# Causal attention with a bias, one core of a Trainium2: tiles 4 to 7 of the attention weights turned partly by DMA in place of TensorE, and some of SyncE's loads moved

## The chip, the cores and the metric

One core of one Trainium2 chip runs the kernel. The metric is device time in microseconds of one execution. The kernel before has a median of 1879.38 us over 3 runs (1878.18 to 1883.01). The profiled execution is a fourth one.

## The reference

Two sequences x of 2048 x 512 (float32) go through one attention layer with 16 heads of 64, one shared key and value head, a bias of 16 x 2048 x 2048, a mask over keys, a causal mask and one null key and value:

```
xn  = layernorm(x, g_in)
q   = (xn @ Wq) * 64**-0.5            # 16 heads of 64
k,v = xn @ Wkv                        # one head, used by all
sim = q k^T + bias, null column first; causal and key mask set to -max
out = softmax(sim) @ [null_v; v]      # per head
y   = x + layernorm(out @ Wo, g_out)
```

## The kernel before

The 2048 queries are cut into 16 tiles of 128 (`QT`). Tile t has t + 1 blocks of 128 keys (causal). Within a tile there are 32 rows: 16 heads times 2 sequences (`STEPS` = 32), a row being the 128 queries of one head of one sequence. The rows of all tiles run in one stream of 512 rows, software-pipelined over the engines. A row's keys are taken in groups of up to four blocks (`GROUP`), and each group's product with V is one step; `steps` lists them. Tiles 0 to 3 have one step a row, tiles 4 to 7 two, tiles 8 to 11 three, tiles 12 to 15 four.

A row goes like this. TensorE makes the scores in pieces of 512 keys from two fp16 products (L833, L835, `scores`). VectorE adds the bias into the float32 buffer `ps` and takes the running minimum of the negated sum (L1345, `add_bias`). ScalarE takes the exponential in place, with the row sum (L996, `exp`). In tiles from `LIFT_FROM` = 8 on the subtracted maximum is first raised by a constant ("lifted", L993), so that the exponentials come out times 16384; in earlier tiles that factor is applied when the weights are cut into halves. `ps` has four row buffers (`ROWS`).

Then the weights must be turned (keys onto partitions) and cut into an fp16 high half and an fp16 low half. There are two ways:
- On TensorE: `turn_p` (L838) transposes each 128x128 block in float32 into a PSUM bank of `tp` (L845), ScalarE copies the high half to `pth` (L946, `p_high`), VectorE subtracts to get the low half in `ptl` (L1098, `p_low`).
- By DMA: GpSimd casts 512 columns of `ps` to the high half in `hl` (L674) and subtracts for the low half (L675, `split`), SyncE issues one DMA transpose of both halves, hl to `pt` (L516, `turn_row`). `hl` has three buffers, `pt` four.

`by_dma(row)` (L221) says which groups go the second way: none in tiles 0 to 7, the first group of four blocks in every row of tiles 8 to 15, and in tiles 12 to 15 also the second group in each fourth row. In `products_of` (L230) the groups of TensorE come first, those of the DMA last. `times_v` (L849) then makes three products with V per block (L869, L871, L873); for a turned row it waits for the landing of its transpose. The next `add_bias` into a ps buffer waits, where the row that had it is turned by DMA, for that row's split.

Each engine runs its own list of instructions, in order. At step s TensorE makes the transposes of step s + 3 (`AHEAD`), scores some rows ahead (`scores_ahead`), the products of step s, and a slice of the side work (projections of the next tile, the output of the last one), spread over the steps by `beside`. ScalarE issues a row's exp when its first step is at most s + 3 + `exp_ahead` (L260): 2 steps in tiles 0 to 7, 5 in tiles 8 to 11, 6 later. For tiles 4 to 7, with two steps a row, that puts the exp of row R at step 2R - 5.

GpSimd has in program order, per row r: `edge` (L592), which puts the causal mask into the diagonal block of a bias row a few rows ahead; the split of row r + 2 where there is one; the denominators and the normalising of eight rows back; once a tile, at r = 3, `rows_out` (L655), four operations on the output tile before last.

SyncE issues the loads and stores and, in the same list, the DMA transposes: for each head h of a tile the transposes of rows up to 2h - 5, then `load_bias` (L489). The bias buffer `bs` has four slots in tiles 0 to 7 and two of double size from tile 8 (`bias_slots`), and a load waits until the row that had the slot has its bias added (`biased`). At h = 3 SyncE loads x for the tile after next (`load_x`, L519), which waits until TensorE has turned the x that lies there. At h = 7 it stores the output of two tiles back and loads the residual.

Of the kernel before, what the change touches and what calls it, by code (L numbers as in the profile page):

```python
# [26 lines left out]
GROUP = 4  # L27
# [5 lines left out]
BODY = 8  # L33
LIFT_FROM = 8
TURN_FROM = 8
TWICE_FROM = 12
APART_FROM = 4
# [5 lines left out]
ROWS = 4  # L43
# [7 lines left out]
def cond_attention(nc, x, bias, cond, mask, g_in, null_bias, wq, wkv, wo, g_out, out):  # L51
    B, N, D = x.shape
    H = bias.shape[0]
# [9 lines left out]
    with ExitStack() as ctx:  # L63
# [157 lines left out]
        def by_dma(row):  # L221

            t = row // STEPS
            if t >= TWICE_FROM and row % ROWS == ROWS - 1:
                return [range(0, GROUP), range(GROUP, 2 * GROUP)]
            if t >= TURN_FROM:
                return [range(0, GROUP)]
            return []

# [26 lines left out]
        def edge_lead(t):  # L256

            return 10 if t < 4 else 6 if t < 8 else 4

        def exp_ahead(t):  # L260

            return {1: 2, 2: 2, 3: 5, 4: 6}[per_row(t)]

# [216 lines left out]
        def _(eng):  # L480
# [8 lines left out]
            def load_bias(t, it, k):  # L489

                L, S = (t + 1) * P, bias_slots(t)
                h = 4 * it + k
                if h < S:
                    if t > 0:

                        last = H - S + h if bias_slots(t - 1) == S else H - 1
                        eng.wait_ge(biased, added(STEPS * (t - 1) + B * last + B - 1))
                else:
                    eng.wait_ge(biased, added(STEPS * t + B * (h - S) + B - 1))
                eng.dma_start(bias_row(t, k, 0, L), bias[h, t * P:(t + 1) * P, 0:L]).then_inc(bias_in[k % S], 16)  # L500
# [29 lines left out]
            for t in range(QT):  # L530
                for h in range(H):

                    while waiting and waiting[0] <= STEPS * t + 2 * h - 5:
                        turn_row(waiting[1])
                        waiting = next(rows, None)
                    load_bias(t, h // 4, h % 4)
                    if h == 3 and t < QT - 2:
                        load_x(t + 2)
# [19 lines left out]
        def _(eng):  # L558
# [42 lines left out]
            def null_shifts(t, it):  # L601

                most = rowmin[:, it % 2, :, 3]
                if is_lifted(t):
                    eng.wait_ge(lifts, STEPS * (t - TURN_FROM) + BODY * (it + 1))
                    most = lifted[:, it % 2, :]
# [327 lines left out]
        def _(eng):  # L934
# [51 lines left out]
            def exp(row):  # L986
# [4 lines left out]
                if is_lifted(t):  # L991
                    most = lifted[:, r // BODY % 2, r % BODY:r % BODY + 1]
                    nc.scalar.activation(most, rowmin[:, r // BODY % 2, r % BODY, 3:4], ACT.Identity, bias=lift  # L993
                                         ).then_inc(lifts, 1)
                    eng.wait_ge(lifts, row - STEPS * TURN_FROM + 1)
                nc.scalar.activation(ps[:, row % ROWS, 0:(t + 1) * P], ps[:, row % ROWS, 0:(t + 1) * P], ACT.Exp,  # L996
# [454 lines left out]
```

## Time and profile before

| | |
|---|---|
| median of 3 runs | 1879.38 us (1878.18 to 1883.01) |
| the profiled execution | 1879.78 us, of it a span of 1878.0 us |
| mean granted TensorE clock | 0.979 of full speed |
| busy in the span | PE 1712.4 us (91%), DVE 1619.9 (86%), ACT 1378.6 (73%), POOL 942.6 (50%) |
| DMA | 260.35 MB moved, 288 transposes issued |

The span is from the first to the last instruction. PE is TensorE's matmuls, PEld its weight loads, DVE is VectorE, ACT ScalarE, POOL GpSimd, SP SyncE. Busy times are unions of instruction times; matmul ends are modelled, so PE's busy time is somewhat too high. A row that says "A <- B" means that A's engine was idle until B released it. A stretch is given from the start of the first exp of one tile to the first exp of the next, which is how the tiles are told apart here.

### The profile page before, as it was taken

Reading aid. Unit: us, or ns where it says so; the run is one execution under the profiler, and the core shown is the slowest. Engines: PE = TensorE matmul, PEld = TensorE weight load, DVE = VectorE, ACT = ScalarE, POOL = GpSimd, SP = SyncE. Lnnn points to the kernel's source line nnn. Section 1 sums busy time; section 2 is a strip of 40 time slices with the busy share of each in tenths; the row PEclk is TensorE's granted clock in tenths of the full one; section 3 lists DMA queues with packets and bytes.
Section 4 is the critical chain, followed back from the end, with each engine's and each line's share of the span. In section 5 each row is a group of like instructions: output and inputs, shape, how many; then the busy total and the mean of one; then the engine's idle time right before and its main releaser. Section 6 shows DMA issues by size and latency. Waiting matters only on the chain.

```text
span 1878.0 us, 59870 instructions
## 1 busy us (share of the span) xinstructions
PE 1712.4 (91%) x22806; PEld 1369.2 (73%) x22806; DVE 1619.9 (86%) x4313; ACT 1378.6 (73%) x2865; POOL 942.6 (50%) x1326
## 2 busy tenths in 40 slices
PE   3689998898989989999998999999999999999997
PEld 2578776677778777777776877876877777787774
DVE  7687887888888978888889899899899898989995
ACT  3587776676777767777777787787787787778784
POOL 3254433232322216677675665566576466557454
PEclk9799999999999999999999999999999999999999
DMA  4033333232322316878778768677677677667873
GB/s 142 28 92 86 86 94 91 72 103 73 114 78 95 108 55 142 184 180 177 169 172 178 161 163 189 150 173 193 165 176 202 161 159 190 165 167 185 187 165 74
DMA packets 358623, 260.35 MB, mean 139 GB/s; under 512 B 310017, under 2 KB 316673, under 8 KB 355330
## 3 DMA queue, kind: packets, MB, share of 16 engines
q1 hardware_dynamic: 356256, 247.78, 53.9%
q10 hardware_dynamic: 2082, 8.73, 2.2%
q8 instruction: 183, 3.00, 0.6%
q14 instruction: 102, 0.84, 0.2%
HBM read 164.18 MB, written 8.39 MB: 92 GB/s over the span
## 4 chain that ended last, share of the span: by engine, by line
PE 61%; DVE 19%; issue 9%; ACT 6%; DMA 3%; POOL 2%; DVEq 0%; POOLq 0%; SPq 0%; ACTq 0%
PE tp L752 16%; PE tp L845 13%; DVE ps L1345 8%; PE sp L833 7%; PE sp L835 6%; PE op L869 5%; PE op L873 4%; PE op L871 4%; DVE ptl L1098 4%; ACT ps L996 3%; PE tp L833 2%; PE tp L835 2%; DVE qa L1098 2%; ACT pth L946 2%; DMA pt<-hl 1%
## 5 line engine op out<-in xcount | busy, mean ns | idle before, releaser
L946 ACT ACTIVATE pth<-tp 128x512 f16<-128x512 f32 (+3 forms) x992 | 500.2, 511 | 250.0 <-PE tp L845 224.1
L1098 DVE SCALAR_TENSOR_TENSOR ptl<-tp,pth 128x512 f16<-128x512 f32 (+3 forms) x992 | 576.6, 582 | 9.1 <-ACT pth L946 7.6
L845 PE MATMUL tp<-ident,ps 128*128 128x128 f32 x3200 | 530.7, 279 | 29.7 <-ACT ps L996 25.5
L996 ACT ACTIVATE ps<-ps,lifted 128x1152 f32<-128x1152 f32 (+7 forms) x256 | 417.4, 1631 | 8.3
L869 PE MATMUL op<-v,pth 128*128 128x64 f16 x3200 | 381.9, 194 | 26.9 <-DVE ptl L1098 25.9
L845 PEld LDWEIGHTS tp<-ident,ps 128*128 128x128 f32 x3200 | 367.2, 142 | 46.6 <-DVE ptl L1098 20.8
L869 PEld LDWEIGHTS op<-v,pth 128*128 128x128 f16 x3200 | 298.1, 99 | 139.8 <-DVE ptl L1098 70.5
L1345 DVE CUSTOM_DVE_ANT_0 ps<-sp,bs,rowmin 128x512 f32<-128x512 f32 (+3 forms) x515 | 340.3, 661 | 64.3 <-PE sp L835 31.3
L873 PE MATMUL op<-v,ptl 128*128 128x64 f16 x3200 | 379.0, 193 | 0.0
L871 PE MATMUL op<-v,pth 128*128 128x64 f16 x3200 | 378.4, 193 | 0.0
L674 POOL CAST hl<-ps 128x512 f16<-128x512 f32 x288 | 176.7, 614 | 393.2 <-ACT ps L996 393.0
L833 PE MATMUL sp<-k,qa 128*128 128x512 f16 (+3 forms) x985 | 349.6, 355 | 24.3 <-DVE rowmin L1345 23.9
L1345 DVE CUSTOM_DVE_ANT_0 ps<-sp,bs,nsn 128x512 f32<-128x512 f32 (+3 forms) x470 | 323.7, 689 | 34.4 <-PE sp L835 17.8
L835 PE MATMUL sp<-k,qb 65*128 65x512 f16 (+3 forms) x985 | 351.3, 357 | 0.0
L675 POOL TENSOR_TENSOR hl<-ps,hl 128x512 f16<-128x512 f32 x288 | 334.5, 1161 | 23.6
L871 PEld LDWEIGHTS op<-v,pth 128*128 128x128 f16 x3200 | 291.8, 98 | 69.8 <-issue 1.8
L873 PEld LDWEIGHTS op<-v,ptl 128*128 128x128 f16 x3200 | 289.3, 98 | 0.0
L996 ACT ACTIVATE ps<-ps,rowmin 128x128 f32<-128x128 f32 (+7 forms) x256 | 197.1, 770 | 1.9 <-DVE rowmin L1345 1.9
L1345 DVE CUSTOM_DVE_ANT_0 ps<-tp,bs,rowmin 128x512 f32<-128x512 f32 (+3 forms) x253 | 155.3, 614 | 14.5 <-DVE rowmin L1345 8.0
L598 POOL TENSOR_SCALAR_AFFINE_SELECT bs<-bs 128x128 f32<-128x128 f32 x256 | 75.5, 298 | 166.8 <-DMA bs<-in_fside_16xSxS 166.1
L752 PE MATMUL tp<-woh,ath 128*128 128x256 f16 (+1 forms) x488 | 135.2, 277 | 16.8 <-DVE atl L1098 16.8
L752 PE MATMUL tp<-xth,wqh 128*128 128x256 f16 x512 | 143.2, 280 | 8.0 <-DVE wql L1098 6.8
(151 smaller groups left out, 3598.6 us busy)
## 6 DMA issues: line engine op xcount, KB each, us to landing
bs<-in_fside_16xSxS SPq DMA_DIRECT2D x16, 1024.0 KB, 5.6
bs<-in_fside_16xSxS SPq DMA_DIRECT2D x16, 960.0 KB, 5.5
bs<-in_fside_16xSxS SPq DMA_DIRECT2D x16, 896.0 KB, 4.8
bs<-in_fside_16xSxS SPq DMA_DIRECT2D x16, 832.0 KB, 5.2
bs<-in_fside_16xSxS SPq DMA_DIRECT2D x16, 768.0 KB, 4.7
bs<-in_fside_16xSxS SPq DMA_DIRECT2D x16, 704.0 KB, 4.9
bs<-in_fside_16xSxS SPq DMA_DIRECT2D x16, 640.0 KB, 4.6
bs<-in_fside_16xSxS SPq DMA_DIRECT2D x16, 576.0 KB, 4.8
```

The costliest lines, as they stand in the source:

```text
L675: nc.gpsimd.tensor_tensor(low, p, high, ALU.subtract).then_inc(split_ready, 1)
L752: ins = nc.tensor.matmul(dst, a, m, start=i == 0, stop=i == len(pairs) - 1, skip_group_check=True)
L833: nc.tensor.matmul(dst, qa[:, t % 2, h, b, :], k1[:, b, a:e], start=True, stop=False, skip_group_check=True)
L835: nc.tensor.matmul(dst, qb[0:DH + 1, t % 2, h, b, :], k2[0:DH + 1, b, a:e], start=False, stop=True, skip_group_check=True).then_inc(scores ...
L845: ins = nc.tensor.transpose(unit_bank(n)[:, i * P:(i + 1) * P], ps[:, row % ROWS, kb * P:(kb + 1) * P], ident[:, :])
L869: nc.tensor.matmul(dst, ph[:, a], v[:, kb, b, 0, :], start=at == 0 and i == 0, stop=False, skip_group_check=True)
L871: nc.tensor.matmul(dst, ph[:, a], v[:, kb, b, 1, :], start=False, stop=False, skip_group_check=True)
L873: ins = nc.tensor.matmul(dst, pl[:, a], v[:, kb, b, 0, :], start=False, stop=last and kb == keys(step)[-1], skip_group_check=True)
L946: return nc.scalar.activation(dst, src, ACT.Copy, scale=scale)
L996: nc.scalar.activation(ps[:, row % ROWS, 0:(t + 1) * P], ps[:, row % ROWS, 0:(t + 1) * P], ACT.Exp, bias=most, scale=-1.0, accum_out=rsum[ ...
L1098: return nc.vector.scalar_tensor_tensor(out=dst, in0=src, scalar=scale, in1=hi_half, op0=ALU.mult, op1=ALU.subtract)
L1345: nc.vector.tensor_tensor_reduce(ps[:, row % ROWS, a:e], piece_bank(q)[:, 0:e - a], bias_row(t, h, a, e), -1.0, least, ALU.add, ALU.min, r ...
```

## The change

It does four things. The group of four blocks is turned by DMA in every second row (rows 1 and 3 of each four) of tiles 4 and 5 and in three of four rows (1, 2 and 3) of tiles 6 and 7; tiles 8 to 15 stay as they are. Lifting begins at tile 4. The exp of tiles 4 to 7 goes two steps further ahead (4 in place of 2). On SyncE, in tiles 0 to 7 the transposes are issued up to row 2h - 9 ahead of head h's bias, x is loaded at head 5 in place of head 3, and the first bias of tile 8 (the ninth) waits for head 13 of tile 7 in place of head 15, since it lies over the slots of heads 12 and 13 only. The diff in full:

```diff
--- before.py
+++ after.py
@@ -31,9 +31,8 @@
 TP = 4
 SP = 2
 BODY = 8
-LIFT_FROM = 8
-TURN_FROM = 8
-TWICE_FROM = 12
+LIFT_FROM = 4
+TURNS_OF_FOUR = {0: 0, 4: 2, 6: 3, 8: 4, 12: 5}
 APART_FROM = 4
 APART, SPARE = TP - 1, TP
 WIDE_FROM = 8
@@ -221,11 +220,9 @@
         def by_dma(row):
 
             t = row // STEPS
-            if t >= TWICE_FROM and row % ROWS == ROWS - 1:
-                return [range(0, GROUP), range(GROUP, 2 * GROUP)]
-            if t >= TURN_FROM:
-                return [range(0, GROUP)]
-            return []
+            of_four = TURNS_OF_FOUR[max(e for e in TURNS_OF_FOUR if e <= t)]
+            place = (3, 1, 2, 0).index(row % 4)
+            return [range(GROUP * g, GROUP * (g + 1)) for g in range(2) if 4 * g + place < of_four]
 
         def products_of(row):
 
@@ -257,9 +254,13 @@
 
             return 10 if t < 4 else 6 if t < 8 else 4
 
+        def turn_lead(t, h):
+
+            return 9 if bias_slots(t) == 4 else 8 if h == 0 and bias_slots(t - 1) == 4 else 5
+
         def exp_ahead(t):
 
-            return {1: 2, 2: 2, 3: 5, 4: 6}[per_row(t)]
+            return {1: 2, 2: 4, 3: 5, 4: 6}[per_row(t)]
 
         def scores_ahead(t):
 
@@ -493,7 +494,7 @@
                 if h < S:
                     if t > 0:
 
-                        last = H - S + h if bias_slots(t - 1) == S else H - 1
+                        last = H - S + h if bias_slots(t - 1) == S else H - 4 + 2 * h + 1
                         eng.wait_ge(biased, added(STEPS * (t - 1) + B * last + B - 1))
                 else:
                     eng.wait_ge(biased, added(STEPS * t + B * (h - S) + B - 1))
@@ -530,11 +531,11 @@
             for t in range(QT):
                 for h in range(H):
 
-                    while waiting and waiting[0] <= STEPS * t + 2 * h - 5:
+                    while waiting and waiting[0] <= STEPS * t + 2 * h - turn_lead(t, h):
                         turn_row(waiting[1])
                         waiting = next(rows, None)
                     load_bias(t, h // 4, h % 4)
-                    if h == 3 and t < QT - 2:
+                    if h == (5 if bias_slots(t) == 4 else 3) and t < QT - 2:
                         load_x(t + 2)
                     if h == 7:
                         if t > 1:
@@ -602,7 +603,7 @@
 
                 most = rowmin[:, it % 2, :, 3]
                 if is_lifted(t):
-                    eng.wait_ge(lifts, STEPS * (t - TURN_FROM) + BODY * (it + 1))
+                    eng.wait_ge(lifts, STEPS * (t - LIFT_FROM) + BODY * (it + 1))
                     most = lifted[:, it % 2, :]
                 else:
                     eng.wait_ge(biased, added(STEPS * t + BODY * it + BODY - 1))
@@ -992,7 +993,7 @@
                     most = lifted[:, r // BODY % 2, r % BODY:r % BODY + 1]
                     nc.scalar.activation(most, rowmin[:, r // BODY % 2, r % BODY, 3:4], ACT.Identity, bias=lift
                                          ).then_inc(lifts, 1)
-                    eng.wait_ge(lifts, row - STEPS * TURN_FROM + 1)
+                    eng.wait_ge(lifts, row - STEPS * LIFT_FROM + 1)
                 nc.scalar.activation(ps[:, row % ROWS, 0:(t + 1) * P], ps[:, row % ROWS, 0:(t + 1) * P], ACT.Exp,
                                      bias=most, scale=-1.0, accum_out=rsum[:, t % 2, 0, r % B, r // B:r // B + 1]
                                      ).then_inc(exp_done, 1)
```

## Rows read from the trace of the kernel before

**Rows 1.** The page: busy us (share of span) of each engine; chain that ended last.
```profile
PE 1712.4 (91%) x22806; PEld 1369.2 (73%) x22806; DVE 1619.9 (86%) x4313; ACT 1378.6 (73%) x2865; POOL 942.6 (50%) x1326
...
PE 61%; DVE 19%; issue 9%; ACT 6%; DMA 3%; POOL 2%; DVEq 0%; POOLq 0%; SPq 0%; ACTq 0%
```

**Rows 2.** Stretches of tiles 4 to 9: length, engines' busy us, PEclk, DMA share, GB/s.
```profile
292.90:388.10 95.20, 82.28 (x1055) 67.68 (x1054) 77.62 (x238) 64.26 (x165) 28.93 (x51) 1.00 0.28 82
388.10:487.60 99.50, 89.21 (x1143) 74.22 (x1142) 84.12 (x238) 71.14 (x166) 27.74 (x49) 1.00 0.28 89
487.60:593.40 105.80, 98.36 (x1273) 80.51 (x1270) 92.57 (x236) 78.11 (x166) 28.19 (x49) 1.00 0.29 94
593.40:710.70 117.30, 109.26 (x1400) 88.14 (x1397) 102.72 (x241) 85.37 (x166) 26.18 (x46) 0.99 0.26 83
710.70:824.90 114.20, 105.04 (x1466) 83.94 (x1464) 98.47 (x295) 87.45 (x197) 79.88 (x107) 0.99 0.81 176
824.90:946.50 121.60, 113.14 (x1589) 90.99 (x1586) 107.74 (x300) 94.23 (x196) 82.00 (x109) 1.00 0.81 175
```

**Rows 3.** Groups, tiles 4 to 7: out<-in shapes xcount | busy us, mean ns | idle before.
```profile
L1098 DVE SCALAR_TENSOR_TENSOR ptl<-tp,pth 128x512 f16<-128x512 f32 x160 | 109.7, 686 | 0.0
...
L1345 DVE CUSTOM_DVE_ANT_0 ps<-sp,bs,nsn 128x512 f32<-128x512 f32 x129 | 96.0, 744 | 25.1 <-PE sp L835 15.9 <-issue 4.7 <-POOL pn L610 3.7
L946 ACT ACTIVATE pth<-tp 128x512 f16<-128x512 f32 x161 | 95.9, 596 | 80.3 <-PE tp L845 62.3 <-PE op L873 17.1
...
L996 ACT ACTIVATE ps<-ps,rowmin 128x1024 f32<-128x1024 f32 x32 | 36.5, 1142 | 0.0
```

**Rows 4.** Timeline in tile 7: start us, us, engine, line, operation.
```profile
651.64 0.42 PEld L845 LDWEIGHTS tp<-ident,ps 128*128 128x128 f32 x4
651.68 0.63 PE L845 MATMUL tp<-ident,ps 128*128 128x128 f32 x4
```

**Rows 5.** Tile lifted, whole span: duration ns min/median/max, first and last start us.
```profile
L993 ACT ACTIVATE lifted<-rowmin,powers x256: 283/286/311, 710.4 to 1845.8; 128x1 f32<-128x1 f32 x128
```

**Rows 6.** Tile hl, whole span: durations as in rows 5, and the landing.
```profile
L674 POOL CAST hl<-ps x288: 603/611/915, 712.3 to 1850.2; 128x512 f16<-128x512 f32 x144
L675 POOL TENSOR_TENSOR hl<-ps,hl x288: 1152/1160/1405, 713.0 to 1850.9; 128x512 f16<-128x512 f32 x144
...
DMA to landing us min/median/max: 3.0/3.2/9.0
```

**Rows 7.** Line 660, whole span: durations as in rows 5.
```profile
L660 POOL TENSOR_TENSOR y<-y,gout x30: 1266/1274/1285, 172.2 to 1857.2; 128x512 f32<-128x512 f32 x30
```

**Rows 8.** Waits, tiles 4 to 7: us in total, times, longest us.
```profile
PE tp L845 <- ACT ps L996: 15.3, 21, 1.7
...
PE tp L804 <- DVE atl L1098: 6.7, 8, 1.6
...
PE sp L833 <- DVE rowmin L1345: 4.3, 8, 2.4
```

**Rows 9.** Waits, tiles 8 and 9.
```profile
PE op L869 <- DVE ptl L1098: 6.2, 8, 0.9
...
PE sp L833 <- DVE rowmin L1345: 4.3, 6, 1.2
...
PE tp L804 <- DVE atl L1098: 2.7, 2, 1.5
...
PEld op L869 <- DMA pt<-hl: 1.7, 2, 1.4
```

**Rows 10.** Waits of SyncE's queue, tiles 4 to 7.
```profile
SPq L522 <- PE tp L771: 41.3, 4, 11.4
```

**Rows 11.** Timeline of VectorE at the first add of tile 8.
```profile
702.44 0.75 DVE L1345 CUSTOM_DVE_ANT_0 ps<-sp,bs,nsn 128x512 f32<-128x512 f32 x1 [3.65 <-POOL pn L610]
```

**Rows 12.** Line 1239 on x: first from 300 to 711 us, then from 711 us on.
```profile
L1239 DVE TENSOR_SCALAR xin<-xin,xst x8: 535/540/1361, 349.6 to 659.9; 128x512 f32<-128x512 f32 x8
...
L1239 DVE TENSOR_SCALAR xin<-xin,xst x12: 535/843/1475, 777.5 to 1461.2; 128x512 f32<-128x512 f32 x12
```

**Rows 13.** Line 1345 in tile 9: durations as in rows 5.
```profile
L1345 DVE CUSTOM_DVE_ANT_0 ps<-sp,bs,nsn x32: 735/743/752, 826.3 to 943.4; 128x512 f32<-128x512 f32 x32
```

## The prediction

> **What bounds the kernel now.** I read the busy totals first, then the stretches of single tiles, the groups of instructions there, and then the waits. Over the whole span TensorE is busy 91% and VectorE 86%, and the chain that ended last runs 61% through PE and 19% through DVE [rows 1]: PE leads, and DVE is linked to it row by row. The change works in tiles 4 to 7, which take 95.2, 99.5, 105.8 and 117.3 us, together 417.8 us [rows 2]. The reader should see there that PE and DVE nearly fill each stretch (tile 7: 109.3 and 102.7 of 117.3), while ACT has 85.4 and POOL only 26.2; and that tile 8, with one more block of keys, takes 114.2 us, less than tile 7. In tile 8 each row has four of its blocks turned by DMA, in tile 7 none. The price of that is also in the row: POOL 79.9 us and a DMA share of 0.81 in place of 0.26. So the trace of before contains the changed regime, one tile later.
>
> **What is removed.** Tiles 4 and 5 turn rows 1 and 3 of each four by DMA (16 rows a tile), tiles 6 and 7 rows 1, 2 and 3 (24 a tile): 80 rows. Each gives up one group of four TensorE transposes, its ACT high half and its DVE low half.
> - PE: the four weight loads of one such group take 0.42 us in a row, and since each transpose follows its load, that is what the group holds the array for, not the 0.63 us with the modelled ends [rows 4]. 80 x 0.42 = 33.6 us. The products with V stay: the same 12 per group, from another tile.
> - DVE: 80 low halves of 686 ns = 54.9 us [rows 3].
> - ACT: 80 high halves of 596 ns = 47.7 us [rows 3].
>
> **What is added.**
> - ACT: tiles 4 to 7 are now lifted, one more small ACTIVATE for each of 128 rows, 286 ns [rows 5]: 36.6 us. ACT ends 11.1 us lighter. It has over 27% of idle time in each tile [rows 2], so neither sign costs. If that cover were gone, 36.6 us would be the price.
> - POOL: a cast of 611 ns and a subtraction of 1,160 ns per turned row [rows 6]: 80 x 1.77 = 142 us. POOL rises from 111.0 us in four tiles [rows 2] to about 253 of some 380, that is 67%, where it is at 70% in tile 8. Hidden; without the cover the ps buffer would come free late, which is the slow rival below.
> - DMA: tile 8 has 0.81 x 114.2 = 92.5 us of DMA time, tile 7 0.26 x 117.3 = 30.5 us: 62 us for 32 transposes, about 1.9 us each. 80 of them add 152 us, so the share goes from 0.28 to about 0.7. Below tile 8's 0.81.
>
> For the four blocks in two halves (eight 128x128 blocks) the row shows 3.2 us from issue to landing [rows 6]. The Trainium skill (VectorE: DVE Perf Modes, The three transpose paths) gives a single 128x128 bf16 block 1309 ns by DMA against 390 ns on TensorE and advises TensorE where the result may go to PSUM. Taken one after the other by that page, eight blocks would be an estimated 10.5 us; the trace disagrees with its 3.2 us for all eight. What the page would make of the time stands with the slow rival.
>
> **The waits that are added or moved.** (1) exp runs two steps (one row) earlier in tiles 4 to 7, where PE waited 15.3 us for it, 21 times [rows 8]. A turned row must now go lift 0.29 [rows 5], exp 1.14 [rows 3], split 1.77 and transfer 3.2 [rows 6]: 6.4 us. By the program the exp of row R stands at step 2R-7 and the turned product at 2R+1: eight steps, four rows, 11.9 us at tile 4's pace and 14.7 at tile 7's. POOL puts four operations of 1.27 us ahead of a split once a tile [rows 7], 5.1 us: still 11.5. The longest landing seen is 9.0 us [rows 6]; both together would exceed it once a tile, by some 5 us, 20 us in four tiles as the far bound; the near bound is tiles 8 and 9, where PE's waits for pt are 1.7 us in 64 rows [rows 9]. I take 2 us, near the second, since that is the same code at the same lead in time.
> (2) The add into a ps row waits for the split of the row four before. The first add stands six steps behind that exp, 8.9 us at tile 4's pace, against at most 1.14 + 0.29 + 1.77 = 3.2 us: nothing, unless POOL is 5 us late.
> (3) On SP, each transpose waits for its split; behind it are the bias loads. The lead of nine rows makes it one whose row is done before the load's own wait for biased. The x load is moved past two bias loads: at head 3 it held SP 41.3 us in four goes until PE had turned x [rows 10]. Behind it stood bias loads only, with rows to spare; with transposes behind it, it would hold them, so the move earns nothing against before and avoids a cost. x is used rows later.
> (4) Tile 8's first bias loads after row 27 of tile 7, not row 31. DVE sits 3.65 us idle before its first add of tile 8 [rows 11], although the row names another releaser long done: it is the load. Bounds 0 and 3.65, worth more if PE was waiting too; I take 2, as PE has rows in stock.
>
> **The sum.** The three largest PE waits of tiles 4 to 7 are 26.3 us, 6.3% of 417.8 [rows 8]; those of tiles 8 and 9 are 13.2 of 235.8, 5.6% [rows 9]. Work without them: 391.5 - 33.6 = 357.9 us. With the old share of waits 382.0 (gain 35.8), with the share of tiles 8 and 9 379.1 (gain 38.7). I take 37.5, less 2 for late landings, plus 2 for the boundary: 37.5 us. A second way: tiles 8 to 9 grow by 7.4 us [rows 2] for a block. Going down from tile 8 and giving back 0.42 us for each row not turned: tile 7 110.2, tile 6 102.8, tile 5 98.8, tile 4 91.4, a gain of 14.6; but tile 8 has three groups and adds a row where tile 7 has two, so this is a floor. With the 11.5 us of the step from 6 to 7 in its place the same count gives 106.1, 94.6, 86.5 and 75.0, a gain of 55.6. The first way lies in the middle. From the profiled execution, 1879.78 us (span 1878.0, 1.8 us around it): 1879.8 - 37.5 = 1842.3. Against the median 1879.38 that is the same 37 us; I say **1842**.
>
> **The rivals.**
> *Partial.* PE's freed time comes back as waiting, because ACT's exp now sits in front of its high halves, or because DVE with its adds (744 ns each [rows 3]) has the pace. For it: PE and DVE are both near full. Against: DVE sheds 54.9 us, more than PE, and ACT sheds too. Price: the floor above, 14.6, up to 20 us gained: about 1862. 8%.
> *More.* The waits for exp go as well. The 15.3 us of [rows 8] on top of 33.6, plus 3.65: 52 us, about 1828. Against: other waits are late next, for ptl and for a scores bank, 6.2 and 4.3 us in tiles 8 and 9 [rows 9]. 6%.
> *Slower: the turned chain sets the pace.* Place: PE's product of a turned row waiting for pt, with four ps rows in the ring. If the chain takes C, a row can't be faster than C/4. With my tile times of some 87, 92, 96 and 106 us, C of 13 us gives a row 3.25 us, 104 us a tile, which loses 17 + 12 + 8 = 37 us: from there the gain is gone. With the 9.0 us landing in every row and 2 us of POOL queue, C is 14.2 us, 113.6 us a tile, 27 + 22 + 18 + 8 = 75 us lost: **1917**. For it: SP, POOL and one DMA queue are in series. Against: 6.4 us typical, and 1.7 us of waits in tiles 8 and 9. 4%. With the page's 10.5 us for a transfer (VectorE: DVE Perf Modes, of the Trainium skill) the chain would be an estimated 13.7 us, past that point; the landings in the rows speak against it.
> *DVE held by POOL.* Normalising rows took a median of 540 ns before tile 8 and of 843 after it for x, up to 1,475 [rows 12], so POOL can hold DVE. 16 such in four tiles at most 0.94 us more each is 15 us on DVE, inside what it sheds. The adds do not slow: 743 ns in tile 9 with POOL at 67%, 744 in tiles 4 to 7 [rows 3, 13]. The Trainium skill (SBUF — State Buffer, SBUF: two separate sides) says that DVE and GpSimd lock a shared port pair for a whole instruction, for DVE only in certain modes or with two SBUF inputs; by that rule the trace agrees, and the hot operations, with PSUM as one input, are free of it. It counts in the partial case.
> *It does not do what it says, or all is hidden:* under 5.6 us of effect. The row choice is plain in the code; 2%.
>
> **Numbers.** Forecast 80%; more 6%, partial 8%, no difference 2%, slower 4%. The range: at the low end 50 us gained, just short of the 52 and 55.6 worked out above, 1830; at the high end 22 us gained, midway between the first way less its landings (30) and the floor of 14.6, 1858. Partial, no difference, slower and most of more lie outside, 18 to 20%. A measurement of this kernel can tell about 0.3%, 5.6 us, from no change. Faster: 80 + 6 + 8 = 94%, less 1 for weak partials: 0.93; same 0.03; slower 0.04.
>
> **What would show it.** Tiles 4 to 7 near 87, 92, 96 and 106 us; 368 casts on hl in place of 288; PE's wait for exp in that stretch down to a few us; waits for pt under 5 us; DVE's 3.65 us gap gone; tiles 9 to 15 unchanged. Wrong if waits on pt or on the split stand at the top of PE's or DVE's list there, if the DMA landing median leaves 3.2 us by far, or if the PE idle time grows as its busy time falls.

## The result, and the profile after

The changed kernel takes 1860.66 us (median of 4 runs, 1858.96 to 1862.33) against 1879.76 us: a ratio of 0.9896, 95% interval 0.9879 to 0.9913. It is 19.1 us faster, where 37 were forecast; the time lies outside the range given, by less than 3 us. The direction was right, the size was off by a factor of two.

The page of the profile after, in three of its parts: the busy times, the chain by engine, and the group of the casts that begin each split.

```profile
PE 1678.7 (90%) x22486; PEld 1331.8 (72%) x22486; DVE 1580.8 (85%) x4233; ACT 1373.5 (74%) x2913; POOL 1075.6 (58%) x1470
...
PE 57%; DVE 21%; issue 9%; ACT 5%; DMA 3%; POOL 3%; DVEq 0%; SPq 0%; POOLq 0%; ACTq 0%
...
L675 POOL CAST hl<-ps 128x512 f16<-128x512 f32 x368 | 225.2, 612 | 518.7 <-ACT ps L997 517.7
```

The work went as counted: 368 casts, so 80 rows more; PE is busy 33.7 us less than in [rows 1], DVE 39 us, POOL 133 us more. The span shrank by 18.3 us only, although waits for exp and at the boundary to tile 8 went as well: the time in which PE is not busy grew from 165.6 to 181.0 us. So nearly half of what PE gave up came back as waiting.

To see where, I cut both traces at ScalarE's copy of the last attention output of a tile, which marks the progress of PE. (The first exp, used in [rows 2], now comes a row earlier, so it would move the marks.) The columns are those of [rows 2]. Tiles 4 to 7 before:

```profile
300.60:394.50 93.90, 80.97 (x1023) 66.66 (x1022) 76.69 (x233) 64.30 (x166) 27.35 (x48) 1.00 0.27 79
394.50:494.30 99.80, 89.65 (x1150) 74.49 (x1148) 84.56 (x236) 71.53 (x165) 27.59 (x48) 1.00 0.28 89
494.30:600.60 106.30, 98.89 (x1279) 81.09 (x1278) 93.20 (x236) 78.54 (x166) 27.97 (x48) 1.00 0.29 94
600.60:717.90 117.30, 109.15 (x1408) 87.81 (x1407) 102.75 (x245) 86.42 (x170) 29.42 (x50) 0.99 0.27 86
```

and after:

```profile
300.00:391.40 91.40, 75.54 (x954) 60.39 (x952) 68.70 (x218) 65.78 (x181) 55.41 (x81) 0.96 0.60 133
391.40:486.90 95.50, 83.19 (x1090) 67.77 (x1088) 77.80 (x221) 72.53 (x182) 55.48 (x78) 1.00 0.58 138
486.90:589.30 102.40, 89.44 (x1187) 70.43 (x1185) 81.76 (x213) 75.85 (x173) 68.40 (x93) 1.00 0.81 159
589.30:697.30 108.00, 99.88 (x1318) 77.55 (x1317) 90.34 (x221) 81.29 (x173) 68.09 (x92) 0.98 0.70 152
```

They gain 2.5, 4.3, 3.9 and 9.3 us, 20 together, where 8, 8, 10 and 11 were forecast. PE's busy time there fell by 30.6 us, and its idle time rose from 38.6 to 49.3 us. The DMA share, 0.58 to 0.81, is 0.68 over the four tiles, near the 0.7 that was worked out. Within tile 7 the last eight rows fell from 31.6 to 25.1 us, and the first eight from 28.6 to 28.4 us: hardly a gain there, with six of the eight rows turned. The first eight rows of the four tiles together gained 0.9 us. Behind the mark of tile 7 the kernel took 1163.0 us in place of 1160.7, so nothing was gained there.

The waits of tiles 4 to 7 after (us in total, times, longest us) answer to [rows 8]:

```profile
PE sp L834 <- DVE rowmin L1346: 20.9, 37, 1.1
...
DVE qa L1099 <- ACT qa L947: 18.9, 22, 1.3
...
ACT lifted L994 <- DVE rowmin L1346: 14.7, 25, 1.4
...
PE tp L805 <- DVE atl L1099: 10.9, 7, 2.5
...
PE tp L753 <- DVE atl L1099: 5.8, 8, 1.1
...
PE tp L753 <- DVE qa L1099: 5.3, 4, 1.6
...
PE op L870 <- DMA pt<-hl: 2.9, 3, 1.4
```

PE's wait for exp, 15.3 us before, is not in the list any more (0.9 us). In its place PE waits 20.9 us for a score bank, which VectorE's add gives back (4.3 before), and 22.0 us in three rows for VectorE's low half of a side unit (`tp` on `atl` or `qa`); before, the same three were 6.7, 4.1 and 0.3 us, 11.1 together. The turned chain, the slow rival of the prediction, is the last line: 2.9 us. And two engines wait for each other's early steps: ScalarE 14.7 us in front of exp for VectorE's add, VectorE 18.9 us for ScalarE's high half of the queries.

The gap at the boundary to tile 8 went as said. VectorE's adds there, the last of tile 7 and the first two of tile 8 (the third line waits only for its own row's minimum), without the gap of 3.65 us in [rows 11]:

```profile
679.65 0.73 DVE L1346 CUSTOM_DVE_ANT_0 ps<-sp,bs,rowmin 128x512 f32<-128x512 f32 x1
...
680.91 0.74 DVE L1346 CUSTOM_DVE_ANT_0 ps<-sp,bs,nsn 128x512 f32<-128x512 f32 x1
...
681.88 0.75 DVE L1346 CUSTOM_DVE_ANT_0 ps<-sp,bs,rowmin 128x512 f32<-128x512 f32 x1 [0.22 <-DVE rowmin L1346]
```

SyncE's queue no longer waits at the x load [rows 10]; it waits for splits, for `biased` and, a little, for the output rows:

```profile
SPq L517 <- POOL hl L676: 180.5, 71, 7.4
SPq L501 <- DVE rowmin L1346: 55.2, 39, 6.9
SPq L504 <- POOL y L664: 9.5, 4, 2.4
```

### The profile page after: what moved, and what is told of

The parts are those of the page before. It is cut to its first block, busy times and chain, and to the rows that moved or that the text cites. A ratio compares the mean times of both kernels' runs of the same rounds, so it can differ in the third digit from the quotient of the medians.

```text
span 1859.7 us, 59422 instructions
## 1 busy us (share of the span) xinstructions
PE 1678.7 (90%) x22486; PEld 1331.8 (72%) x22486; DVE 1580.8 (85%) x4233; ACT 1373.5 (74%) x2913; POOL 1075.6 (58%) x1470
## 4 chain that ended last, share of the span: by engine, by line
PE 57%; DVE 21%; issue 9%; ACT 5%; DMA 3%; POOL 3%; DVEq 0%; SPq 0%; POOLq 0%; ACTq 0%
PE tp L753 15%; PE tp L846 11%; DVE ps L1346 9%; PE sp L834 6%; PE sp L836 6%; PE op L870 5%; PE op L874 4%; PE op L872 4%; DVE ptl L1099 4%; DVE qa L1099 2%; DMA pt<-hl 2%; PE tp L836 2%; PE tp L834 2%; ACT ps L997 2%; ACT pth L947 1%
## 5 line engine op out<-in xcount | busy, mean ns | idle before, releaser
L947 ACT ACTIVATE pth<-tp 128x512 f16<-128x512 f32 (+3 forms) x912 | 450.1, 503 | 217.3 <-PE tp L846 209.0
L997 ACT ACTIVATE ps<-ps,lifted 128x640 f32<-128x640 f32 (+11 forms) x384 | 544.0, 1417 | 12.5
L1099 DVE SCALAR_TENSOR_TENSOR ptl<-tp,pth 128x512 f16<-128x512 f32 (+3 forms) x912 | 521.6, 572 | 10.7 <-ACT pth L947 9.2
L675 POOL CAST hl<-ps 128x512 f16<-128x512 f32 x368 | 225.2, 612 | 518.7 <-ACT ps L997 517.7
L846 PE MATMUL tp<-ident,ps 128*128 128x128 f32 x2880 | 480.1, 279 | 11.4 <-ACT ps L997 10.6
L676 POOL TENSOR_TENSOR hl<-ps,hl 128x512 f16<-128x512 f32 x368 | 427.5, 1162 | 30.4
L870 PE MATMUL op<-v,pth 128*128 128x64 f16 x2880 | 344.9, 194 | 25.7 <-DVE ptl L1099 24.7
L870 PEld LDWEIGHTS op<-v,pth 128*128 128x128 f16 x2880 | 267.8, 99 | 131.0 <-DVE ptl L1099 72.7
L872 PE MATMUL op<-v,pth 128*128 128x64 f16 x2880 | 341.6, 193 | 0.0
L872 PEld LDWEIGHTS op<-v,pth 128*128 128x128 f16 x2880 | 262.5, 98 | 59.0 <-issue 1.2
L870 PE MATMUL op<-v,pt 128*128 128x64 f16 x1472 | 168.6, 193 | 6.7 <-DMA pt<-hl 6.7
L870 PEld LDWEIGHTS op<-v,pt 128*128 128x128 f16 x1472 | 136.8, 98 | 51.2 <-DMA pt<-hl 11.2
L874 PE MATMUL op<-v,pt 128*128 128x64 f16 x1472 | 167.8, 193 | 0.0
L1346 DVE CUSTOM_DVE_ANT_0 ps<-tp,bs,rowmin 128x512 f32<-128x512 f32 (+3 forms) x253 | 155.3, 614 | 14.6 <-DVE rowmin L1346 8.0
L872 PE MATMUL op<-v,pt 128*128 128x64 f16 x1472 | 167.5, 193 | 0.0
```

Of the source, the lines that this page charges most:

```text
L676: nc.gpsimd.tensor_tensor(low, p, high, ALU.subtract).then_inc(split_ready, 1)
L846: ins = nc.tensor.transpose(unit_bank(n)[:, i * P:(i + 1) * P], ps[:, row % ROWS, kb * P:(kb + 1) * P], ident[:, :])
L870: nc.tensor.matmul(dst, ph[:, a], v[:, kb, b, 0, :], start=at == 0 and i == 0, stop=False, skip_group_check=True)
L872: nc.tensor.matmul(dst, ph[:, a], v[:, kb, b, 1, :], start=False, stop=False, skip_group_check=True)
L874: ins = nc.tensor.matmul(dst, pl[:, a], v[:, kb, b, 0, :], start=False, stop=last and kb == keys(step)[-1], skip_group_check=True)
L947: return nc.scalar.activation(dst, src, ACT.Copy, scale=scale)
```

## The experiments

Each was measured beside the kernel before on the same chip, several of them in one session; "gain" is the difference of the medians of that session, so gains of different sessions compare within about 2 us. There is a second reason for care with small differences. In all runs but those with `spread` or `two_sides` in their name the program from tile 8 on is the same, and in their traces it took between 1155.7 and 1164.3 us. So I also give the time of tiles 4 to 7 in the trace, between the marks used above: 417.3 us before, 397.3 in the change. Diffs are against the changed kernel, unless said.

**SyncE's part alone** (`sync_alone`).

```diff
-LIFT_FROM = 4
-TURNS_OF_FOUR = {0: 0, 4: 2, 6: 3, 8: 4, 12: 5}
+LIFT_FROM = 8
+TURNS_OF_FOUR = {0: 0, 8: 4, 12: 5}
...
-            return {1: 2, 2: 4, 3: 5, 4: 6}[per_row(t)]
+            return {1: 2, 2: 2, 3: 5, 4: 6}[per_row(t)]
```

> Only SyncE's part of the change (x load, order of loads, first bias of tile 8), nothing turned in tiles 4 to 7, no lifting there, exp as before. Theory A (the boundary from tile 7 to 8 is worth 5 to 7 us by itself and the turned rows gave only some 14 us): 1873 to 1875 us, gain all in the last quarter of tile 7. Theory B (the boundary gain needs the turned rows): within 2 us of 1879.8.

1873.61 us against 1878.73, ratio 0.9978 (0.9967 to 0.9990): gain 5.1. Theory A holds by its time, but not by its place. The last eight rows of tile 7 did fall from 31.6 to 27.9 us with no other edit (before, 3.4 us of them were at the granted clock of 0.50, here none). But tiles 4 to 7 take 415.5 us, only 1.8 less than before; the rest of what this trace gains lies ahead of tile 4 and behind tile 7.

**Nothing turned** (`no_turns`): the second `TURNS_OF_FOUR` line only, lifting and exp as in the change.

> The whole change with nothing turned in tiles 4 to 7: lifting from tile 4, exp two steps earlier and SyncE's part stay. Theory A (exp earlier and lifting put ACT's wait for DVE's adds in front of its high halves, which costs in itself): slower than sync_alone by 3 to 8 us, and PE still waits for score banks more than before. Theory B (exp earlier removes PE's waits for exp, the banks bind only when PE is lighter): faster than sync_alone by 3 to 10 us.

1870.12 us, ratio 0.9960 (0.9947 to 0.9973): gain 8.6. By elimination the 80 turned rows are worth 19.1 - 8.6 = 10.5 us. Theory B, at the lower end. Tiles 4 to 7 take 411.6 us, so there the turned rows are worth 14.3. Against this run PE is busy 31.7 us less in the change and idle 17.4 us more. Two of its waits here:

```profile
PE tp L805 <- DVE atl L1099: 9.5, 7, 2.3
PE sp L834 <- DVE rowmin L1346: 9.4, 22, 0.9
```

So with the turned rows the wait for a score bank grows from 9.4 to 20.9 us, the three for a side unit from 16.1 to 22.0 together, and 2.9 us for pt are new.

**Nothing turned, nothing lifted** (`no_lift`): as above, with `LIFT_FROM = 8`.

> The change with nothing turned and nothing lifted in tiles 4 to 7: only exp earlier and SyncE's part. Theory A (lifting costs nothing beside other work): within 2 us of no_turns, 1870. Theory B (its 37 us on ACT come partly through): 1862 to 1867 us.

1867.62 us against 1878.37: gain 10.8. So the earlier exp is worth some 5.6 us over `sync_alone`, and lifting costs 2.1; in tiles 4 to 7 (409.2 us) it is 6.3 and 2.4. The time falls between the two theories.

**The change without lifting** (`turned_no_lift`): `LIFT_FROM = 8`; it leaves the factor of 16384 out of the turned rows' weights.

> The change without lifting in tiles 4 to 7: leaves the factor of the turned rows out of their weights, all else as in the change. Theory A (with PE lighter, ACT's extra 37 us are on the path): 1852 to 1857 us. Theory B (they lie beside other work): 1858 to 1861 us.

1855.94 us against 1878.35: gain 22.4. Lifting costs 3.3 us where rows are turned (2.7 in tiles 4 to 7, 394.6 us). Theory A, small.

**exp as before** (`exp_back`): only the `exp_ahead` lines of the first diff. **exp a step further** (`exp_further`): 5 in place of 4.

> The whole change with exp as far ahead as before (2 steps in tiles 4 to 7). Theory A (the earlier exp is what makes ACT, then DVE, then PE's score banks late): faster than the change, 1850 to 1857 us, unless PE's waits for pt grow from 3 to more than 10 us. Theory B (the earlier exp is needed for the chain of a turned row): slower than 1860.7 by 5 us or more, with waits on pt on top of PE's list.

> The change with exp one step further still (5 in place of 4 in tiles 4 to 7). Theory A (the turned chain is short of lead, the splits come late because exp does): 1853 to 1858 us. Theory B (exp would now stand at the step in which its add is made, and ACT stalls on DVE ahead of its high halves): 1862 to 1880 us, with ACT's wait for rowmin above 20 us in tiles 4 to 7.

1892.57 us (ratio 1.0091, 1.0072 to 1.0111) and 1905.39 us (1.0147, 1.0128 to 1.0165): both slower than the kernel before. Of the leads 2, 4 and 5 only 4 gains; 3 was not run. `exp_back` came as theory B said, except that PE's wait for exp, not the one for pt, leads the list; `exp_further` lies above both theories. Waits of tiles 4 to 7 with exp as before:

```profile
PE tp L846 <- ACT ps L997: 36.0, 37, 1.9
...
PE op L870 <- DMA pt<-hl: 9.6, 9, 2.6
```

and with one step more than in the change:

```profile
ACT lifted L994 <- DVE rowmin L1346: 115.5, 105, 2.2
...
PE sp L834 <- DVE rowmin L1346: 39.4, 36, 2.3
```

With too little lead PE waits 36 us for exp and 9.6 us for the turned rows; with too much, ScalarE stands 115.5 us in front of exp, waiting for adds that are not made yet, and all its later work is late: the high halves, then VectorE, then PE's score banks (39.4 us). The rival "ACT's exp now sits in front of its high halves" is real; at 4 it costs 14.7 us of ScalarE's time.

**No chain** (`no_chain`): leaves the split and the DMA transpose of the turned rows of tiles 4 to 7 out; their products read `k1`.

```diff
-                turned[step] = len(turned_step)
...
+                if row >= STEPS * 8:
+                    turned[step] = len(turned_step)
...
+                elif step not in turned:
+                    ph, pl = k1[:, b, 0:CHUNK], k1[:, b, 0:CHUNK]
```

> Leaves out, in tiles 4 to 7, the split on GpSimd and the DMA transpose of the turned rows; their products with V read other data that is there long before. Everything else as in the change. Theory A (the chain of the turned row, exp to split to DMA to PE, and the ps buffer that the split holds, cost nearly nothing, as 3 to 8 us of waits on pt say): 1853 to 1860 us. Theory B (the chain is where the missing 18 us went): 1840 to 1846 us.

1849.85 us, ratio 0.9858 (0.9843 to 0.9872): gain 28.9, 9.8 more than the change. It fell between the two theories: the chain costs some 10 us (8.6 in tiles 4 to 7, 388.7 us), and even without it the turned rows bring 20.3 us of 33.6.

**The split without the transpose** (`split_only`, then `split_alone`). GpSimd splits, nothing is transposed in tiles 4 to 7, and their products read `k1`. In `split_only` the add's wait was set one split too late (in tiles 4 and 5 on the row two before); `split_alone`, whose edit is shown, has it on the row four before, as the change.

```diff
+                    at_once = len(early)
+                    early[row] = [at_once]
...
+                    if row - ROWS in early:
+                        eng.wait_ge(split_ready, early[row - ROWS][-1] + 1)
```

> As no_chain (products of the turned rows of tiles 4 to 7 read other data, no DMA transpose), but GpSimd still makes the splits, and VectorE's add still waits for the split of the row that had the ps buffer. Theory A (the ps buffer held by a late split is what the chain costs): 1856 to 1861 us. Theory B (the transfer that lands late, or its place in the DMA queue, is what it costs): 1849 to 1852 us, as no_chain.

> As no_chain, with GpSimd's split of the turned rows kept and the add's wait set on the split of the row four before (in split_only the wait stood one split too late, on that of the row two before). No DMA transpose, products read other data. Theory A (the split and the ps buffer it holds cost nothing, as the gap of a median 6 us between split and add in the change says; the chain's cost is the landing): 1849 to 1852 us, as no_chain. Theory B (the split on GpSimd costs by itself): 1856 to 1861 us.

1865.53 us (gain 12.8) and 1860.70 us (gain 17.7). `split_only` lies above both theories; `split_alone` came as theory B said. By the medians it takes what the change takes; in tiles 4 to 7 it takes 394.9 us, 2.4 less, about PE's wait of 2.9 us for pt. So the DMA transposes cost 2 to 3 us, which the medians do not tell from nothing, and the split on GpSimd costs some 10 us by the medians (1860.7 against 1849.9). In the two traces 6.2 us of that lie in tiles 4 to 7 and 5.2 outside them, where the program is the same, so only the 6.2 can be followed. They don't come through the ps buffer: even in `split_only`, where VectorE waited 24 us for splits, the time rose by 5 us only. One way by which they come is in the timelines of the first attention units of tile 4. The change, with the row L1240 merging two normalisations of x:

```profile
347.30 2.27 DVE L1240 TENSOR_SCALAR xin<-xin,xst 128x512 f32<-128x512 f32 x2
...
347.54 0.63 PE L805 MATMUL tp<-ident,att 128*128 128x128 f32 x4
...
348.07 1.21 POOL L676 TENSOR_TENSOR hl<-ps,hl 128x512 f16<-128x512 f32 x1
...
348.81 0.57 ACT L947 ACTIVATE ath<-tp 128x512 f16<-128x512 f32 x1
...
350.16 0.68 DVE L1099 SCALAR_TENSOR_TENSOR atl<-tp,ath 128x512 f16<-128x512 f32 x1
...
350.89 0.66 PE L805 MATMUL tp<-ident,att 128*128 128x128 f32 x4 [2.41 <-DVE atl L1099]
```

and `no_chain`, in which nothing is split:

```profile
347.83 0.99 DVE L1243 TENSOR_SCALAR xin<-xin,xst 128x512 f32<-128x512 f32 x2
...
348.07 0.64 PE L806 MATMUL tp<-ident,att 128*128 128x128 f32 x4
...
349.35 0.57 ACT L950 ACTIVATE ath<-tp 128x512 f16<-128x512 f32 x1
...
349.96 0.69 DVE L1102 SCALAR_TENSOR_TENSOR atl<-tp,ath 128x512 f16<-128x512 f32 x1 [0.47 <-ACT ath L950]
...
350.71 0.66 PE L806 MATMUL tp<-ident,att 128*128 128x128 f32 x4 [1.68 <-DVE atl L1102]
```

The reader should follow one side unit: PE's transposes into the side bank, ScalarE's high half `ath`, VectorE's low half `atl`, and only then PE's next unit. Ahead of `atl` VectorE normalises x twice: 0.99 us in `no_chain`, 2.27 us in the change, with a split running on GpSimd beside it. In `no_chain` VectorE is through in time and waits 0.47 us for `ath`; in the change `ath` is there first. `atl` starts 2.62 us after PE's transposes in place of 1.89, and PE's next unit waits 2.41 us in place of 1.68. Over tiles 4 to 7 the eight normalisations of x take a median of 541 ns in `no_chain`,

```profile
L1243 DVE TENSOR_SCALAR xin<-xin,xst x8: 534/541/1317, 347.8 to 639.7; 128x512 f32<-128x512 f32 x8
```

and 1,164 in `split_alone`:

```profile
L1246 DVE TENSOR_SCALAR xin<-xin,xst x8: 620/1164/1377, 347.6 to 644.2; 128x512 f32<-128x512 f32 x8
```

That is the rival "DVE held by POOL" at its place. Splits are not the only work of GpSimd that does it: in `no_turns`, with no split in these tiles, the median is 900 ns. A long wait also has a second consequence. Right after the longer wait the granted clock of TensorE is 0.50 for 6.7 us in the change, that is 1.2 GHz of 2.4, and PE makes 40 matmuls (stretch, columns as in [rows 2]),

```profile
352.30:359.00 6.70, 5.58 (x40) 4.21 (x37) 2.73 (x9) 2.81 (x8) 2.01 (x3) 0.50 0.40 90
```

where in `no_chain` it stays at 1.00 and PE makes 80 in 7.0 us:

```profile
353.00:360.00 7.00, 5.96 (x80) 5.11 (x79) 4.30 (x15) 4.16 (x13) 0.87 (x2) 1.00 0.15 43
```

But the same happens in `no_lift`, in which nothing is split there and two normalisations of 1.72 us with other work of VectorE lie ahead of `atl`. PE's wait at this place, and the stretch behind it:

```profile
350.92 0.66 PE L805 MATMUL tp<-ident,att 128*128 128x128 f32 x4 [2.19 <-DVE atl L1099]
...
352.50:359.30 6.80, 5.91 (x39) 4.58 (x38) 3.22 (x9) 3.14 (x8) 0.00 (x0) 0.50 0.15 42
```

So the lower clock follows the longer wait, whatever made it, and the split is one of several causes of that wait.

The eight rows around it took 24.8 us in `split_alone` and 21.9 in `no_chain`, 2.9 of the 6.2 us by which these two differ in tiles 4 to 7. Over the four tiles, with the same matmuls, PE is busy 3.9 us longer in `split_alone`, where 10.2 us of the time stand at the lower clock and none in `no_chain`, and idle 2.3 us longer. Stretches at the lower clock sum to 79.3 us in `split_alone`, 77.3 in the change and 60.6 in `no_chain`; much of the difference lies in tiles 9 to 13 (17.1 us in `split_alone`, 3.4 in `no_chain`), whose program is the same. Why those tiles differ, no run here tells.

**Three score banks** (`three_banks`), at the cost of a bank of the transposed groups.

```diff
-        GROUPS = {0: [0, 1, 2, APART, SPARE], APART_FROM: [0, 1, 2, SPARE], WIDE_FROM: [0, 1, 2]}
-        SCORES = {0: [("sp", 0), ("sp", 1)], WIDE_FROM: [("sp", 0), ("sp", 1), ("tp", SPARE)]}
+        GROUPS = {0: [0, 1, 2, APART, SPARE], APART_FROM: [0, 1, 2]}
+        SCORES = {0: [("sp", 0), ("sp", 1)], APART_FROM: [("sp", 0), ("sp", 1), ("tp", SPARE)]}
```

> The change with tiles 4 to 7 using three PSUM banks for scores and three for the transposed groups, in place of two and four. Theory A (PE's waits for a score bank, 21 us in tiles 4 to 7 of the change, are real lost time and come from having two banks): 1848 to 1855 us, those waits under 8 us. Theory B (the bank wait only shows that DVE is late, whatever the number of banks): within 3 us of 1860.7, the waits move to ptl or to the transposes.

1857.97 us against 1878.37: gain 20.4. Theory B, just within its 3 us. The wait for the bank, 20.9 us, is gone and has become one for `ptl`, while that for the side unit stays:

```profile
PE op L870 <- DVE ptl L1099: 17.7, 21, 1.6
...
PE tp L805 <- DVE atl L1099: 11.1, 5, 2.9
```

So the score bank was only where VectorE's lateness showed.

**Order on ScalarE** (`side_first`): in tiles 4 to 7 the side high halves ahead of the exp of the same step.

```diff
+                side_first = step >= 0 and APART_FROM <= tile_of(steps[step][0]) < 8
+                if side_first:
+                    for e, lo, hi in beside[step]:
+                        if hi == COST[e[1]]:
+                            other(*e)
```

> The change with one order altered on ScalarE in tiles 4 to 7: the high halves of the side work (queries, attention output, y) stand ahead of the exp of the same step, not behind it. Theory A (in-order coupling: ACT waits at lifted for DVE's add while DVE waits for ACT's qa, y and ath high halves, 33 us in tiles 4 to 7): 1850 to 1857 us, DVE's wait for qa under 10 us. Theory B (ACT waits for PE's side products in either order): 1858 to 1870 us, since exp is then late.

1857.69 us (1850.32 to 1860.05) against 1878.35: gain 20.7, with a wide spread. Undecided: between the theories, and VectorE's wait for `qa` stayed at 18.7 us.

**No turns in the first eight rows** (`turns_late`).

```diff
+            if t < 8 and row % STEPS < BODY:
+                return []
```

> The change with nothing turned in the first eight rows of tiles 4 to 7 (60 rows turned, not 80). Theory A (in those rows the side work of the queries makes ACT and DVE the pace, and the turns gain nothing there, as each first quarter's 0.3 us says): 1859 to 1862 us. Theory B (the turned rows gain evenly, 14 us over 80): 1863 to 1866 us.

1860.22 us against 1878.35: gain 18.1, within 1 us of the change. Theory A: 20 of the 80 turned rows are worth nothing that can be measured. An even share of the 10.5 us would have been 2.6, near the limit of what the medians tell apart, but the traces agree: the first eight rows of the four tiles take 106.6 us here, 107.0 in the change and 107.3 in `no_turns`. They are the rows in which most of the query units of the side work run (12 of a tile's 16 high halves of queries).

**A second side bank** in tiles 4 to 7 (`two_sides`; the score banks stay at two, but the transposed groups have three banks in place of four), **attention units apart** (`spread_att`, in all tiles), and **both** (`two_sides_spread`).

```diff
+            return tp[:, SPARE if number[t, kind, i] in second else APART, :]
...
+                        eng.wait_ge(side_free, n if (n in second) == (n - 1 in second) else n - 1)
...
-        BESIDE = [("q", i) for i in range(8)] + [
-            ("k", 0), ("att", 0), ("v", 0), ("att", 1), ("att", 2), ("att", 3), ("out", 0), ("out", 1), ("out", 2),
+        BESIDE = [("q", i) for i in range(5)] + [
+            ("att", 0), ("q", 5), ("att", 1), ("q", 6), ("att", 2), ("q", 7), ("att", 3),
+            ("k", 0), ("v", 0), ("out", 0), ("out", 1), ("out", 2),
```

> The change with a second PSUM bank for the side work of tiles 4 to 7, used in turn with the first (transposed groups have three banks there, not four). Theory A (TensorE's waits for the side bank, 24 us in tiles 4 to 7 of the change, set the pace in the rows with side units): 1848 to 1855 us, waits of tp on atl and qa under 8 us. Theory B (VectorE is late by its own order of work, the bank only shows it): 1857 to 1862 us, the waits move to score banks or ptl.

> The change with the four attention-output units of the side work, of four products each, placed between query units in place of one step apart, in all tiles. Theory A (each of these waits of up to 2.4 us for atl is lost time, and starts a stretch at the half clock): 1850 to 1856 us. Theory B (the time comes back at the next wait): 1858 to 1862 us.

> Both: second side bank in tiles 4 to 7 and attention units apart. Theory A: 1843 to 1851 us, gains add. Theory B: within 3 us of the better of the two alone.

1853.47 (gain 24.7), 1846.30 (gain 31.9) and 1831.56 us (gain 46.6, ratio 0.9755, 0.9740 to 0.9769), all against 1878.19. `two_sides` came as theory A said; the other two are faster than theory A, `two_sides_spread` by 11 us. By tiles it is less simple. `two_sides` brings tiles 4 to 7 from the change's 397.3 to 390.1 us. `spread_att` alone leaves them at 396.1, since PE then waits for `atl` one unit later; 10.2 us of its gain over the change lie in tiles 1 to 3, which show no stretch at the lower clock any more. Both together give 382.8 us there, more than the sum of the two. PE's waits for a side unit are gone from the list of tiles 4 to 7:

```profile
PE sp L848 <- DVE rowmin L1360: 31.1, 44, 1.5
...
DVE qa L1113 <- ACT qa L961: 21.7, 23, 2.5
...
PE op L884 <- DMA pt<-hl: 2.2, 3, 1.2
```

**What the turned rows are worth then** (`two_sides_no_turns`, `spread_no_turns`): `two_sides_spread` and `spread_att` with nothing turned in tiles 4 to 7.

> As two_sides_spread, with nothing turned in tiles 4 to 7. Theory A (the side bank hid what the turned rows free): 1864 to 1870 us, so that turning is worth 15 to 25 us here, against 9 with one bank. Theory B (turned rows are worth the same 9 us): 1855 to 1860 us.

> spread_att with nothing turned in tiles 4 to 7. Theory A (turned rows are worth more once the attention units no longer wait one step apart): 1860 to 1868 us, 14 us or more above spread_att. Theory B (worth the same 9 us): 1853 to 1858 us.

1889.13 us against 1878.19, and 1867.72 against 1880.89. The first missed both theories and doesn't compare cleanly: PE waits 52 us for `ptl` there, so, it seems, three banks don't do for the transposed groups when none is turned by DMA. The second does: gain 13.2 against 31.9, so the turned rows are worth 18.7 us once the attention units stand apart, in place of 10.5: theory A by the medians, though the five times of `spread_no_turns` spread from 1863.4 to 1875.4. In tiles 4 to 7 alone their worth rises from 14.3 us (411.6 less 397.3) to 20.3 (416.4 less 396.1), and most of that rise is that the unturned rows got slower.

**All together** (`two_sides_first`): `two_sides_spread` with `side_first`.

> two_sides_spread with ScalarE's side high halves ahead of exp in tiles 4 to 7. Theory A (VectorE's wait for qa, 22 us there, still delays the adds and so the score banks, 31 us): 1822 to 1829 us. Theory B (with two side banks the order no longer matters, or exp comes late): 1830 to 1836 us.

1826.95 us against 1880.89, ratio 0.9724 (0.9705 to 0.9742): gain 53.9, the best of all, some 35 us below the change and 54 below the kernel before. Here the order on ScalarE does pay, 4.6 us by the medians and 6.9 in tiles 4 to 7 (376.0 us); PE's wait for score banks fell from 31.1 us, and that for the turned rows grew from 2.2:

```profile
PE sp L848 <- DVE rowmin L1365: 22.0, 36, 1.5
...
PE op L884 <- DMA pt<-hl: 7.2, 8, 2.6
```

## Why the prediction was wrong

*The sum* failed at one step: "Work without them: 391.5 - 33.6 = 357.9 us. With the old share of waits 382.0". The work came as said: less its three largest PE waits the stretch after is 359.7 us. The waits did not. At the old share, 6.3%, they would be 24.1 us; measured, the three largest are 37.6 of 397.3 us, 9.5%. The reason, as far as the runs show it: these waits are in loops in which one engine hands its result to the next and waits for the buffer to come back, and their length is what the round trip takes less what PE has to do meanwhile. With less to do, PE waits longer. In the first eight rows of each tile this took the whole gain (`turns_late`).

Of the 33.6 us, 14.3 arrived in tiles 4 to 7. Some 6.2 went to the split, 2.4 to the transposes and at most about 1 to lifting (the turned rows are worth 11.6 us without it, 22.4 less 10.8, against 10.5). That leaves some 10 us of waits for VectorE, the one for a score bank above all, which stays at 21.1 us in `no_chain`. No run took these away alone; `three_banks` moved the wait to another place. `two_sides` and `two_sides_spread` show that the loop through the one side bank costs time, 7 and 14.5 us of tiles 4 to 7 with the spacing. They don't show that it was the turned rows' gain that was lost in it: the clean control, two side banks with nothing turned and four banks for the groups, is missing, and `spread_no_turns` says mostly that the unturned rows got slower. So that part stays open.

*The check by tile 8* gave the floor of 14.6 us gained and was set aside with the words "so this is a floor". Measured at PE's own marks the four tiles gained 20, nearer to it than to the 35.8 of the first way. Tile 8 carries the same side work through one bank too, which may be why; no run tests that.

*Turned chain:* 2 us taken for late landings; PE waits 2.9 us for pt, and the transposes cost 2.4 us in tiles 4 to 7 (`split_alone`). Right. The slow rival didn't come about, but `exp_back` shows that its ground is near: with two steps less lead the change is slower than the kernel before.

*POOL costed at nothing* ("Hidden"): wrong by 6.2 us in tiles 4 to 7, some 10 by the medians. The cover I named was the ps buffer, and it held. At the one place followed, the cost came by the path of the rival "DVE held by POOL", which I bounded by the work, 15 us on DVE "inside what it sheds". There the normalisations stand just ahead of a side unit's low half, for which PE waits: 1.28 us more of them made PE's wait 0.73 us longer, and the lower clock came behind it. That the whole 6.2 us come this way is not shown.

*What DVE and ACT shed* was sized too large: DVE is busy 38.6 us less in tiles 4 to 7, not 54.9, and ACT 5.3, not 11.1. For DVE part of it is in the timelines, where a low half of 0.69 us starts the next operation 0.6 us after its own start, and part is the longer normalisations.

*Lifting* ("neither sign costs"): it costs 2.1 to 3.3 us. *The earlier exp:* PE's wait for it went as forecast, 15.3 to 0.9 us, and is worth 5.6 us. *The boundary:* 2 us taken, 5.1 measured for SyncE's part by the medians. The last eight rows of tile 7, where the gap of 3.65 us stood, fell by 3.7 us, so my "PE has rows in stock" took too much off. But tiles 4 to 7 as a whole fell by 1.8 us only in that trace, so how much of the 5.1 us is the boundary's stays open.

*The terms as measured,* each from a difference of two runs: 5.1 for SyncE, 5.6 for exp, -2.1 for lifting, 10.5 for the turned rows, 19.1 in all. In tiles 4 to 7 of the traces the same differences are 1.8, 6.3, -2.4 and 14.3 us, 20.0 in all. *Partial*, given 8%, was the case that came, with about its price (1862) and by a cause that it half named: PE's freed time came back as waiting, but for a bank and a round trip, not for the pace of an engine. DVE is busy for 80% of the stretch, so its work alone doesn't set the pace.

## What to carry to other kernels

Work taken off the busiest engine was worth its time here only where that engine wasn't waiting for a round trip. Before putting a price on it, list the hand-overs with one buffer (here the single side bank through three engines), and compare the round trip with what the engine does meanwhile. A cheap test is to remove the work in one part of the loop only, as `turns_late` did. If a stretch gains nothing, try a second buffer, or putting the small units apart: here the two together brought 27.5 us more by the gains, against 10.5 for the offload, and more than the sum of both alone.

## What was unexpected of the hardware

With GpSimd's splits beside it VectorE's normalisation of an SBUF tile takes twice as long, a median of 1,164 ns in place of 541 (900 with GpSimd's other work alone, in `no_turns`), while the adds (744 ns) and low halves (685 ns), which read PSUM, keep their time. The Trainium skill (SBUF — State Buffer, SBUF: two separate sides) describes this as a port pair that one of the two engines holds for a whole instruction, VectorE only in certain modes or with two SBUF inputs. The single normalisations of up to 1,377 ns, about 540 and most of a split's subtraction of 1,160, agree.

A wait of TensorE can come back with interest. After the wait of 2.41 us the clock was granted at half for 6.7 us and half as many matmuls were made; after the 2.19 us of `no_lift` it was half for 6.8 us; where the wait was 1.68 us (`no_chain`) or 1.63 (before) it was not lowered. In `two_sides_spread` all such stretches sum to 54.9 us, against 78.1 before. The same program in tile 13 took 157.4 us with a mean granted clock of 0.98 and 155.8 with 1.00.
